# Two blocks in a body of the mixture loops, with two weight buffers each, where there were three

**Trace summary.** One profiled execution on the slowest core, in us unless ns is written; L12 is line 12 of the kernel. 1 busy time (PEld: TensorE's weight loads), 2 busy tenths in 40 slices (PEclk: granted clock), 3 DMA queues, 4 the chain that ended last, 5 costly groups with the idle time before them and its releaser, 6 DMA issues.

```text
span 1077.8 us, 16974 instructions
## 1 busy us (share of the span) xinstructions
PE 836.7 (78%) x4323; PEld 698.6 (65%) x4323; DVE 477.7 (44%) x1393; ACT 215.2 (20%) x595; POOL 264.2 (25%) x253
## 2 busy tenths in 40 slices
PE   5668789978999965991998668459961857599997
PEld 4556578767778854880885456348850655488886
DVE  5016655443546553114475645402117462055554
ACT  2210001115666721331003121012321010100000
POOL 2038787007787303004000000210012002000000
PEclk9989989998999965995999879569995878699999
DMA  9954375234363106972000000269941002399995
GB/s 206 239 152 110 85 217 138 84 98 130 84 216 86 48 2 203 319 246 59 1 0 1 1 0 1 77 215 325 333 157 37 1 1 72 127 296 315 306 299 187
DMA packets 121100, 147.39 MB, mean 137 GB/s; under 512 B 37769, under 2 KB 86570, under 8 KB 121059
## 3 DMA queue, kind: packets, MB, share of 16 engines
q1 hardware_dynamic: 62123, 79.43, 23.9%
q10 hardware_dynamic: 31576, 39.72, 11.4%
q0 software_dynamic: 27360, 27.76, 10.0%
HBM read 120.13 MB, written 26.52 MB: 136 GB/s over the span
## 4 chain that ended last, share of the span: by engine, by line
PE 51%; POOL 15%; DMA 11%; DVE 9%; issue 7%; ACT 2%; DVEq 2%; ACTq 1%; SPq 0%; POOLq 0%; PEldq 0%
PE PS L812 20%; POOL arena L536 10%; PE PS L991 6%; PE PS L980 5%; PE PS L1009 4%; PE PS L878 4%; PE PS L885 3%; DMA relation_table<-arena 3%; POOL arena L515 2%; POOL moe_slots L505 2%; DMA arena<-relation_table,GI 2%; DMA arena<-in_L_ffn_w2s 1%; DMA arena<-rows_by_leaf 1%; DMA moe_slots<-XN,slot 1%; PE PS L1080 1%
## 5 line engine op out<-in xcount | busy, mean ns | idle before, releaser
L536 POOL DMA_INDIRECT arena<-relation_table,GI x160 | 196.6, 1229 | 158.3 <-issue 158.3
L812 PE MATMUL PS<-arena,XT 128*125 128x256 f32 x768 | 173.1, 388 | 15.6 <-ACT arena L643 8.8
L812 PEld LDWEIGHTS PS<-arena,XT 128*125 128x125 f32 x768 | 146.7, 192 | 41.3 <-issue 18.1
L1449 DVE TENSOR_SCALAR arena<-io,EF 125x625 bf16<-125x625 f16 x180 | 82.3, 457 | 146.2 <-PE PS L885 142.9
L878 PE MATMUL PS<-arena 125*125 125x313 bf16 x720 | 131.5, 306 | 10.0 <-ACT arena L656 10.0
L885 PE MATMUL PS<-arena 125*125 x360 | 121.0, 419 | 20.9 <-SPq L397 20.2
L878 PEld LDWEIGHTS PS<-arena 125*125 125x125 bf16 x720 | 99.2, 141 | 34.6 <-ACT arena L656 11.6
L1901 DVE SCALAR_TENSOR_TENSOR arena<-PS,arena 125x256 f32<-125x256 f32 x152 | 73.5, 484 | 76.0 <-PE PS L812 71.0
L656 ACT ACTIVATE arena<-arena,WP 125x125 bf16<-125x125 f32 x270 | 87.2, 391 | 47.2 <-DVE arena L1452 39.1
L505 POOL DMA_INDIRECT moe_slots<-XN,slot x20 | 23.8, 1191 | 230.1 <-DVEq L1566 224.6
L980 PE MATMUL PS<-arena 128*128 128x128 f32 x576 | 75.1, 286 | 5.4 <-DVE arena L1592 5.4
(11 more groups left out here) (371 smaller groups left out, 876.5 us busy)
## 6 DMA issues: line engine op xcount, KB each, us to landing
arena<-in_L_ffn_w SPq DMA_DIRECT2D x42, 512.0 KB, 5.8
arena<-in_L_ffn_w2s SPq DMA_DIRECT2D x76, 256.0 KB, 4.3
arena<-in_L_ffn_w2s ACTq DMA_DIRECT2D x76, 256.0 KB, 4.1
arena<-in_L_ffn_W SPq DMA_DIRECT2D x30, 512.0 KB, 5.2
relation_table<-arena ACTq DMA_DIRECT2D x40, 240.0 KB
moe_slots<-zrow SPq DMA_DIRECT2D x2, 3456.0 KB, 15.0
arena<-moe_slots SPq DMA_DIRECT2D x36, 128.0 KB, 3.9
moe_slots<-arena ACTq DMA_DIRECT2D x36, 128.0 KB, 5.4
```

The lines of the kernel that those rows point to most:

```text
L536: pool.indirect_dma_start(out=MSG[:, c, :], out_offset=None, in_=tables[layer], in_offset=bass.IndirectOffsetOnAxis(ap=GI[:, c:c + 1], axi ...
L812: last = pe.matmul(dst, XT[:, k, rows(t)], w[:, k, :] if n is None else w[:, k, n], start=start and k == 0, stop=stop_ and k == KD - 1, sk ...
L1449: v.tensor_scalar(OHS[:, b, 0:N], io16[:], EF[:, 0, col], None, ALU.is_equal)
```

**Starting point.**

- time, median of 3 (range): 1076.98 us (1076.01 to 1078.82)
- profiled execution, its own time: 1079.54 us
- its span in the trace: 1077.8 us
- TensorE (PE) busy: 836.7 us, 78%
- weight loads of the first mixture: 30 of 512 KB: 15 blocks, 5 bodies
- weight loads of the second mixture: 42 of 512 KB: 21 blocks, 7 bodies
- 452.5 to 465.0 us (first mixture): PE busy 11.86 of 12.50 us, granted clock 1.00, DMA share 0.97, 317 GB/s
- 745 to 760 us (second mixture): PE busy 14.48 of 15.00 us, granted clock 1.00, DMA share 0.98, 328 GB/s

**Task.**

```python
# layer 0: top 2 of 8, unweighted
_, idx = jax.lax.top_k(x @ Wg + bg, 2)
mf = jax.nn.one_hot(idx, 8).sum(axis=-2)
h = jax.nn.gelu(jnp.einsum('td,edh->teh', x, W1) + b1[None], approximate=False)
y = jnp.einsum('teh,ehd->ted', h, W2) + b2[None]
out = jnp.einsum('ted,te->td', y, mf)
# layer 2: top 2 of 16, softmax weights, relu, then a layer norm of x + moe
h = jax.nn.relu(jnp.einsum('bsh,ehf->bsef', x, w1) + b1)
expert_out = jnp.einsum('bsef,efh->bseh', h, w2) + b2
```

**Patch.** A body handles two blocks in place of three, each with its own buffers, and the table of blocks is one block longer, so that its length is a multiple of two. All `for b in range(UB)` loops shrink with it. The third block's calls are gone from TensorE's, VectorE's and SyncE's loops, and SyncE issues the first block's rows ahead of the second W1.

```diff
-UB = 3
-MAXB = 27
+UB = 2
+MAXB = 28
...
-        bex = view(13760, [1, MAXB + 2])
-        bodies = view(13800, [1, MAXB // UB])
+        bex = view(13840, [1, MAXB + 2])
+        bodies = view(13880, [1, MAXB // UB])
...
                     load_w1(0)
+                    load_tokens(0)
                     load_w1(1)
-                    load_tokens(0)
                     load_tokens(1)
                     load_w2(0)
-                    load_tokens(2)
-                    load_w1(2)
                     load_w2(1)
-                    load_w2(2)
...
                     tokens(i, 0)
                     tokens(i, 1)
                     hidden(i, 0)
-
-                    tokens(i, 2)
                     hidden(i, 1)
                     outputs(i, 0)
-                    hidden(i, 2)
                     outputs(i, 1)
-                    outputs(i, 2)
...
                     tokens(i, 0)
                     tokens(i, 1)
-                    tokens(i, 2)
                     outputs(i, 0)
                     outputs(i, 1)
-                    outputs(i, 2)
```

**Forecast.** Both mixture loops were taken as bounded by TensorE; shorter but more numerous bodies summed to -1.2 us, late weights added 1.7 us, nearly cancelling: 1077.5 us, range 1073.5 to 1088 us.

**Effect.** Slower: a run takes 0.86% more time than it did.

The changed kernel takes 1086.89 us in the median of five runs (1083.35 to 1090.57), the kernel before 1076.98 us (1076.01 to 1078.88): a ratio of 1.0086, 95% interval 1.0058 to 1.0114. It is slower by some 10 us. The profiled execution is the shortest of the five (its own time 1083.35 us, span 1081.6 us), so its trace shows the smaller part of the loss.

A forecast was written before the change was run, and what follows sets the result against it.

The forecast's parts named there:

- the likeliest case: Both mixtures: 7 and 10 bodies, in sum -1.2 us, nearly cancelled by 1.7 us for weights; 1077.5 us, same 0.42.
- the third block's 3.75 us: Each body, on TensorE: transposes 0.23, hidden products 1.78 and half the last pair of output products 1.74 us drop out.
- 0.23 added for the table: First mixture: third block's transposes no longer cover ScalarE's table load, so 8.66 us a body becomes 8.9.
- The count of bodies, 7 and 10: First and second mixture: likeliest 7 x 8.9 = 62.3 against 62.1, and 10 x 8.28 = 82.8 against 84.2 us.
- 0.1 us for weights: Both mixtures: two buffers are tight for weight loads, so about 0.1 us a body is added, 1.7 us in all.
- The rest, the wait for VectorE's copy and the turn of the loop included: Each body: paid once for two blocks instead of three, leaving 8.28 us in the second mixture, 8.66 in the first.
- 6.2 us against a landing of 5.8: Weight loads, two buffers: 8.28 - 2.05 = 6.2 us from end of one use to next; median landing 5.8; tight.
- The strongest way to slower: Both mixtures: 15 or 21 filled blocks, an eighth or eleventh body half empty, about 1086 us; one in three for at least one.

The follow-up runs named there:

- only the first body put right: Against the changed kernel: each mixture's first body requests both W1 loads ahead of its rows, later bodies keep the change's order; 1091.7 us, ratio to before 1.0119.

**Why the range held and the likeliest case did not.**

The forecast named 1077.5 us, no change, as the likeliest case, in a range of 1073.5 to 1088. The first comparison's 1086.9 us lies inside, through a cost that the forecast did not have; four later runs of the same kernel had a median of 1095.0 us, which lies outside.

**The outcome and its cause.** The change made the kernel slower by some 10 us (1086.9 against 1077.0 us, ratio 1.0086), and the cause is the order in which SyncE asks for the loads, in a body that has become too short for it. Neither the shorter body nor the two buffers per weight cost this by themselves: with another order both stayed and the loss was gone. In the changed loop the request for the second block's rows stands behind that block's W1, which cannot be requested before the second hidden products end. In bodies of two only the output products, 3.47 us, follow them in the body; the rows then take 3.3 to 5.6 us to land in the later bodies of the profiled execution, and TensorE stands still at the start of the next body. With both blocks' rows asked for ahead of W1 in SyncE's loop and nothing else changed, the kernel took 1077.1 us, and the changed kernel on the same chip 1095.0 us: 17.9 us from the order alone.

**The arithmetic of TensorE's work was right.** The forecast took the third block's 3.75 us off a body of 12.03 us and got 8.28 us for the second mixture. With both blocks of rows requested ahead of W1 the bodies take 8.28 us. In the first mixture 8.66 us was worked out and 0.23 added for the table that ScalarE loads in every body (1.28 us in the trace) and that the third block's transposes would no longer cover; with the rows ahead the bodies took 8.64 us there, so the addition was not needed. The count of bodies, 7 and 10, was right as well. The forecast was therefore close to the time of another kernel: with the rows ahead in all bodies 1077.1 us, against 1077.5 forecast, and with the first body's W1 also requested early 1072.9 us. That the first of these comes so close is partly luck: the forecast held 3.3 us that did not occur (0.23 us in seven bodies, 0.1 us for weights in seventeen), and that kernel lost 3.8 us at its two starts, where the first hidden products came 5.70 and 5.54 us after the landing of the dispatch in place of 3.58 and 3.86.

**The step that failed.** "The rest, the wait for VectorE's copy and the turn of the loop included, is paid once for two blocks instead of three" took it that nothing new enters the body. The time from the freeing of a buffer to its next use was worked out for the weights, 6.2 us against a landing of 5.8, and not for the rows. The rows' time was the shorter one, and the diff lets one see why: their buffer is free from the start of the body, but the request waits in SyncE's order until the second hidden products are over. In the trace of the changed kernel the second block's buffer is free at 738.96 us, the request goes out at 743.26, and TensorE could have gone on at 746.21, 2.95 us later. The later bodies of the changed kernel took 8.95 us in the second mixture and 9.1 in the first, where 8.28 and 8.64 are enough with the rows ahead. A rough count puts the missing term at 9 x 0.67 + 6 x 0.46 = 8.8 us. Two starts come on top, because the second W1 was no longer requested ahead of the dispatch's end: to the first hidden products they grew by 2.1 and 1.4 us, of which the forecast had nothing. Together that is 12.3 us. Measured from the landing of the dispatch to that of the last store, the two mixtures took 71.1 + 96.6 us in the changed kernel and 66.8 + 89.0 with both W1 first in the first body and both blocks' rows first in the later ones, 11.9 us less. The forecast's own sum, with 8.64 us a body in the first mixture and nothing for weights, is 3.0 us below the kernel before; with 12.3 us added it is 9.3 us above, where 9.9 were measured.

The Trainium skill, "DMA: Bandwidth & Descriptors", section "Anatomy of one DMA — SWDGE (gpsimd) path", states that "any semaphore wait happens on the issuing sequencer before dispatch", while the DMA engines only work off their queues. The section is on DMAs that GpSimd issues; for these loads, issued by SyncE, the trace agrees: the request for rows goes out 0.24 us after that for W1 has been issued (743.02 to 743.26), 4.3 us after its own buffer came free.

**The weights stalled no later body.** The forecast added 0.1 us a body for weight loads that land late with two buffers, and named stalls of 0.3 us as a danger. In the changed kernel TensorE's waits in the later bodies of the second mixture, 10.2 us in all, are for rows alone; with the rows ahead in the later bodies they are 4.8 us for VectorE's copies in nine bodies and none for a weight. Two buffers were enough. The loads of the second mixture even landed a little sooner, 5.1 us in the median against 5.8.

**The strongest way to slower was another one.** The forecast gave one chance in three to an eighth or eleventh body, half empty, for about 1086 us. There was none. That the measured 1086.9 us lies beside the 1086 named for it is chance.

**Why rows behind W1 did no harm before.** In bodies of three, the second hidden products were followed by two more blocks' worth of products, 7.0 us, before the next transposes. With the new order put into bodies of three, the body still took 12.03 us and the kernel 1081.0 us, 2.6 more than the 1078.45 us measured for the kernel before on that chip; its trace shows the loss mainly at the start, where the first transposes came 5.98 and 5.18 us after the dispatch in place of 2.25 and 2.56. With the old order put into bodies of two, the kernel took 1098.9 us. It takes both together, the short body and the second block's rows behind W1.

**What the wait sets off.** In the trace of the changed kernel from the four later runs (median 1095.0 us), hidden products that followed a wait of 2.40 us took 4.95 us, against 3.59 us at a granted clock of 1.00. The clock was 0.50 from 768.3 to 770.4 us, the lower of its two levels of 1.2 and 2.4 GHz, and 1.00 again from 771.1 us on; the mean was 0.72. So a wait can be paid twice. Four later bodies of that trace ran so, each 1.3 to 1.6 us longer, together 5.8 of the 12.6 us by which its two mixtures exceed those of the first trace of the same kernel. The Trainium skill, "TensorE: Matmul & The Clock Gate", section "Part 1: The HAM clock gate", says that the clock has these two states and is set by how busy the engine has been of late; the rows agree in that both states occur and the lower one came after TensorE had stood still. Not every wait brought it down, and the length of the wait alone does not tell which: in the kernel with only the first body put right, the hidden products after a wait of 2.26 us ran at 1.00 and those after a wait of 1.82 us at 0.67. What decides was not shown.

**What stays open.** With the first body alone put right, the start fell from 4.96 and 4.55 to 2.12 and 2.67 us, but the kernel took 1091.7 us and not the 1082 expected. The changed kernel itself took 1083 to 1091 us in five runs and 1092 to 1097 us in four later ones, while the kernel before stayed at 1077.0 and 1077.1 us, so 1091.7 and 1086.9 cannot be set against each other. What the start alone is worth while the rows still come late was not settled. Why rows land now after 3.2 and now after 5.5 us, and why the changed kernel took 8 us more in the four later runs, stays open too.

**What to carry to other kernels.**

Requests that one engine issues in order should stand in the order in which their buffers come free: here a small load behind a wait for a late buffer got that wait as well, although its own buffer had been free for 4.3 us, and the order alone was worth 17.9 us. When a loop body is shortened, work out for every load in it, the small ones first, the time from its request to its use, and set it against the landing times in the trace; what had 7 us to spare in the longer body may have 3 in the shorter. And a loop's first turn may want another order than the later ones: there the rows waited for the dispatch, and weights ahead of them cost nothing.

**What the runs showed of the hardware that was not expected.**

- A load of 128 KB issued right behind one of 512 KB took 3.3 to 5.6 us to land in the later bodies of the second mixture of the changed kernel, at its worst longer than the median of weight loads four times its size (5.2 us). The first rows of the kernel before, after weights requested early, took 2.0 and 2.3 us.
- The same changed kernel took 1083 to 1091 us in five runs and 1092 to 1097 us in four later ones, with the kernel before at 1077.0 and 1077.1 us beside them. The kernel with rows ahead in every body took 1075.66 to 1081.65 us beside the later four.
- The granted clock fell to 0.50 for two to three microseconds in single bodies in the middle of a loop whose hidden products otherwise ran at 1.00; over the stretches shown its mean was 0.66 and 0.72.
